# Layer 0 of an eight-core transformer kernel: six PSUM banks in the first key products, x transposed in pairs, value products moved ahead of the exchange of maxima

**Profile.** One profiled execution on the slowest core, in us unless ns is written; L12 is line 12 of the kernel. 1 busy time (PEld: TensorE's weight loads), 2 busy tenths in 40 slices (PEclk: granted clock), 3 DMA queues, 4 the chain that ended last, 5 costly groups with the idle time before them and its releaser, 6 DMA issues.

```text
span 331.8 us, 4815 instructions; the slowest of 8 cores (328.7 to 331.8 us)
## 1 busy us (share of the span) xinstructions
PE 303.3 (91%) x1863; PEld 178.4 (54%) x1863; DVE 150.4 (45%) x299; ACT 137.2 (41%) x302; POOL 56.1 (17%) x68
## 2 busy tenths in 40 slices
PE   7888999966989889899899999998999999999996
PEld 2666887643544634344445555445866665544552
DVE  0648826657445192334775588512430275030000
ACT  3534436756342747424876446502223243300210
POOL 1415300665014020004441100000000000000000
PEclk9988999999699999999999999999999999999889
DMA  7999991006999680499876656443000199955600
GB/s 182 257 323 307 321 352 68 3 2 163 315 335 326 254 250 2 134 278 307 282 245 213 194 188 190 116 170 95 0 3 1 34 298 320 338 200 174 174 0 32
DMA packets 12599, 61.76 MB, mean 186 GB/s; under 512 B 1440, under 2 KB 2208, under 8 KB 7328
## 3 DMA queue, kind: packets, MB, share of 16 engines
q1 hardware_dynamic: 12576, 61.45, 58.6%
HBM read 60.65 MB, written 0.26 MB: 184 GB/s over the span
## 4 chain that ended last, share of the span: by engine, by line
PE 67%; DVE 13%; ACT 6%; issue 4%; DMA 4%; SPq 3%; POOL 2%; DVEq 0%; ACTq 0%
PE psum L340 45%; ACT area_a L1044 5%; DMA area_b<-x_dram 4%; PE psum L422 4%; DVE area_a L1524 3%; PE psum L508 2%; PE psum L438 2%; PE psum L731 2%; SPq L917 2%; PE psum L718 1%; DVE ln_stats L1428 1%; DVE l_m L1525 1%; PE psum L848 1%; DVE area_b L1535 1%; PE psum L681 1%
## 5 line engine op out<-in xcount | busy, mean ns | idle before, releaser
L1044 ACT ACTIVATE area_a<-psum 128x512 f32<-128x512 f32 (+5 forms) x129 | 51.6, 426 | 106.5 <-PE psum L340 56.9
L340 PE MATMUL psum<-ring,area_a 128*128 128x512 f32 (+2 forms) x114 | 52.4, 600 | 1.4 <-DVE area_a L1598 1.0
L340 PE MATMUL psum<-ring,xT 128*128 128x512 f32 (+2 forms) x100 | 41.5, 561 | 0.6 <-ACT xT L1044 0.6
L340 PEld LDWEIGHTS psum<-ring,area_a 128*128 128x128 f32 (+1 forms) x114 | 20.8, 192 | 23.4 <-issue 22.6
L971 POOL TENSOR_TENSOR ln_rstd<-ln_ve,minus_half 128x1 f32<-128x1 f32 (+1 forms) x11 | 7.0, 632 | 151.7 <-DVE ln_ve L1430 151.7
L340 PE MATMUL psum<-area_a,xT 128*128 128x512 f32 (+3 forms) x68 | 27.2, 546 | 1.5 <-ACT xT L1044 1.5
L340 PEld LDWEIGHTS psum<-ring,xT 128*128 128x128 f32 x100 | 18.5, 193 | 17.1 <-issue 12.6
L340 PE MATMUL psum<-area_ar 128*128 128x512 f32 x96 | 24.7, 414 | 3.1 <-DVE area_ar L1456 3.1
L1448 DVE SCALAR_TENSOR_TENSOR X<-psum,tanh_g,X 128x512 f32<-128x512 f32 x6 | 4.5, 751 | 45.0 <-PE psum L340 43.1
L422 PE MATMUL psum<-area_ar 128*128 128x512 f32 x96 | 24.1, 399 | 0.1
L340 PEld LDWEIGHTS psum<-area_ar 128*128 128x128 f32 x96 | 18.7, 201 | 8.2 <-POOL area_ar L966 4.4
(11 more groups left out here) (166 smaller groups left out, 428.6 us busy)
## 6 DMA issues: line engine op xcount, KB each, us to landing
ring<-stream_dram SPq DMA_DIRECT2D x25, 1024.0 KB, 10.5
area_a<-stream_dram SPq DMA_DIRECT2D x10, 1024.0 KB, 9.1
area_b<-f_dram SPq DMA_DIRECT2D x6, 1024.0 KB, 15.1
ring<-stream_dram SPq DMA_DIRECT2D x5, 768.0 KB, 5.4
area_b<-ctx_dram SPq DMA_DIRECT2D x8, 256.0 KB, 7.4
area_a<-stream_dram SPq DMA_DIRECT2D x2, 768.0 KB, 5.2
area_b<-f_dram SPq DMA_DIRECT2D x2, 704.0 KB, 12.1
area_b<-l0w_dram SPq DMA_DIRECT2D x4, 256.0 KB, 7.4
```

The lines of the kernel that those rows point to most:

```text
L340: mm = nc.tensor.matmul(dst, lhs, rhs, start=first and n == 0, stop=last and n == len(terms) - 1)
L1044: return nc.scalar.activation(dst, src, function, **kw)
```

**Starting point.**

| what | value |
|---|---|
| time, median of 3 runs | 332.94 us (331.64 to 342.07) |
| the profiled execution's own time | 333.62 us |
| span of its slowest core (core 3) | 331.8 us |
| spans of the eight cores | 328.7 to 331.8 us |
| TensorE matmul busy | 303.3 us (91%) |
| VectorE, ScalarE, GpSimd busy | 150.4, 137.2, 56.1 us |
| mean DMA rate | 186 GB/s |
| chain that ended last, by engine | PE 67%, DVE 13%, ACT 6%, DMA 4% |

**Reference program.**

```python
def _L0_xattn_ref(q, v, k, Wq, bq, Wk, bk, Wv, bv, head_num):
    ...
    Q = proj(q, Wq, bq)
    K = proj(k, Wk, bk)
    V = proj(v, Wv, bv)
    scores = jnp.einsum('bqd,bkd->bqk', Q, K) / jnp.sqrt(jnp.asarray(hd, jnp.float32))
    attn = jax.nn.softmax(scores, axis=0)
    res = jnp.einsum('bqk,bkd->bqd', attn, V)
    ...
...
x = x + jnp.tanh(g_xattn[0]) * _L0_xattn_ref(_layernorm(x, axis=-1), ctx_4096, ctx_4096, L0_xattn_Wq, L0_xattn_bq, L0_xattn_Wk, L0_xattn_bk, L0_xattn_Wv, L0_xattn_bv, 16)
```

**Change tried.** The first loop of key products runs six tiles instead of four, the two of feature tile 2 in the banks of the ring gemm. The transposes of x then run two and two, with the two remaining key tiles between. ScalarE's and VectorE's evictions and high parts are reordered to suit. All four value chunks are multiplied before the product that swaps the maxima; before, the last one came after it. One product whose result nobody reads (SUM_WARM) stands ahead of the sums, in the bank that the sums then overwrite.

```diff
--- before.py
+++ after.py
@@ -44,6 +44,7 @@
 RING, RING_MORE = 4, 2
 SLOTS = RING + RING_MORE
 START_WARM = 4
+SUM_WARM = 1
 LN_WARM = {1: 0, 2: 0, 3: 0, 4: 0, 5: 0, 6: 0, 7: 4}
 L2_LAG = 5
 MAGIC = 1.5 * 2.0 ** 23
@@ -314,6 +315,10 @@
             hi, lo = (xa_hi, xa_lo) if t < T // 2 else (ctx_hi, ctx_lo)
             return tuple(a[:, :, t * P:(t + 1) * P] for a in (hi, lo))
+        def l0_key_ring(ht):
+
+            return quad if ht < 2 else gemm
+
         def l0_score_ring(ht, r):
             return ((quad,) * 4, (turn, turn, quad, quad), (quad, quad, turn, turn), (quad, quad, gemm, gemm))[ht][r]
@@ -389,15 +394,15 @@
                 mm = nc.tensor.matmul(psum[:, turn.banks[0], :], xn[:, 0, 0:P], xn[:, 0, :], start=True, stop=True)
             mm.then_inc(zeros_read, 1)
-            first = [(ht, half) for half in range(2) for ht in range(2)]
-            dsts = [quad.fill(pe, ("l0k", *at)) for at in first]
+            first = [(ht, half) for half in range(2) for ht in range(3)]
+            dsts = [l0_key_ring(ht).fill(pe, ("l0k", ht, half)) for ht, half in first]
             for kc in range(KC):
                 pe.wait_ge(wk_ready, kc + 1)
-                for dst, at in zip(dsts, first):
-                    pe.wait_ge(ctx_ready, 2 * kc + at[1] + 1)
-                    mm = product(dst, l0_terms(ctx_hi, ctx_lo, wk_hi, wk_lo, kc, *at), kc == 0, kc == KC - 1)
+                for dst, (ht, half) in zip(dsts, first):
+                    pe.wait_ge(ctx_ready, 2 * kc + half + 1)
+                    mm = product(dst, l0_terms(ctx_hi, ctx_lo, wk_hi, wk_lo, kc, ht, half), kc == 0, kc == KC - 1)
                     if kc == KC - 1:
-                        mm.then_inc(quad.ready, 1)
+                        mm.then_inc(l0_key_ring(ht).ready, 1)
             def l0_keys(ht, half):
                 dst = gemm.fill(pe, ("l0k", ht, half))
@@ -429,7 +434,7 @@
                 dst = [l0_score_ring(ht, r).fill(pe, ("l0s", ht, r)) for r in range(4)]
                 for t in range(T):
                     if t % 4 == 0:
-                        (quad if ht < 2 else gemm).copied(pe, ("l0k", ht, t // 4))
+                        l0_key_ring(ht).copied(pe, ("l0k", ht, t // 4))
                         gemm.copied(pe, ("l0q", ht, t // 4))
                     for r in range(4):
                         part = slice(32 * r, 32 * r + 32)
@@ -453,13 +458,11 @@
                 steps(scores)
                 steps(queries)
-            l0_keys(2, 0)
             pe.wait_ge(ident_in, 16)
             l0_turn(0)
             l0_turn(1)
-            l0_keys(2, 1)
+            l0_keys(3, 0)
             l0_turn(2)
-            l0_keys(3, 0)
             l0_turn(3)
             l0_keys(3, 1)
             l0_turn(4)
@@ -493,14 +496,12 @@
             steps(last_scores, T // 2)
             l0_values(range(0, 1))
             steps(last_scores)
-            l0_values(range(1, KC))
+            l0_values(range(1, KC + 1))
             swapped = turn.fill(pe, "l0ms")
             pe.wait_ge(mx_ready, 1)
             nc.tensor.matmul(swapped[:, 0:S], swap, l0_mx[:, :], start=True, stop=True).then_inc(turn.ready, 1)
-            l0_values(range(KC, KC + 1))
-
-
             dst = quad.fill(pe, "l0sum")
+            keep_warm(dst, SUM_WARM)
             for r in range(4):
                 pe.wait_ge(l0_exp, PAIRS - 2 + r + 1)
                 p = PAIRS - 2 + r // 2
@@ -1120,25 +1121,29 @@
                 evacuate(ring_, key, l0_k[:, ht, half * HALF:(half + 1) * HALF], ring_.filled(act, key), ACT.Identity, bias=param("bk")[:, ht:ht + 1])
             act.wait_ge(params_in, 16)
+            def wq_round(i):
+                act.wait_ge(wq_in_sem[i], 16)
+                for kc in (2 * i, 2 * i + 1):
+                    copy(wq_hi[:, kc, :], wq_in[:, kc, :]).then_inc(wq_hi_done, 1)
+
             l0_keys(quad, 0, 0)
-            l0_keys(quad, 0, 1)
+            wq_round(0)
+            l0_keys(quad, 1, 0)
             l0_hi(0)
             l0_hi(1)
-            for kc in range(KC):
-                act.wait_ge(wq_in_sem[kc // 2], 16)
-                copy(wq_hi[:, kc, :], wq_in[:, kc, :]).then_inc(wq_hi_done, 1)
+            wq_round(1)
             l0_hi(2)
-            l0_keys(quad, 1, 0)
-            l0_keys(quad, 1, 1)
             l0_hi(3)
+            l0_keys(gemm, 3, 0)
+            l0_keys(quad, 0, 1)
             copy(tanh_g[:, :], param("gates"), ACT.Tanh).then_inc(tanh_ready, 1)
-            l0_keys(gemm, 3, 0)
             l0_keys(gemm, 3, 1)
             l0_hi(4)
             l0_hi(5)
             l0_queries(0, 0)
             l0_hi(6)
             l0_hi(7)
+            l0_keys(quad, 1, 1)
             l0_queries(1, 0)
             l0_queries(0, 1)
             l0_first(0)
@@ -1485,16 +1490,16 @@
             dve.wait_ge(zeros_read, 1)
             l0_norm(0)
             l0_norm(1)
+            l0_keys(2, 0)
             inverse(1)
             l0_norm(2)
             l0_lo(0)
             l0_norm(3)
             l0_lo(1)
-            l0_keys(2, 0)
+            l0_keys(2, 1)
             l0_stats(4)
             l0_stats(5)
             l0_lo(2)
-            l0_keys(2, 1)
             inverse(2)
             l0_norm(4)
             l0_lo(3)
```

**Forecast.** Layer 0 was taken as bound by TensorE with VectorE close behind. Gains of 1.4 us (keys) and 1.5 us (maxima and sums) made 2.9 us off some 332.4 us: 329.5 us, range 327.3 to 332.3.

**Outcome.** New time over old: 1.0588, so slower.

| what | before | after |
|---|---|---|
| time of every execution of the first comparison, us | 332.94, 331.64, 342.07, 341.48 | 352.21, 351.50, 348.13, 351.42 |
| median, us | 337.21 | 351.46 |
| span of the slowest core in the trace, us | 331.8 | 350.4 |
| span of the other cores in the trace, us | 328.7 to 331.7 | 337.4 to 347.7 |

The change made the kernel slower: the ratio of after to before is 1.0588 (95% interval 1.0485 to 1.069).

What follows compares the result with a forecast made beforehand.

Steps and rivals of the forecast that it cites:

- The step that failed: Around the exchange of maxima: the fourth value product and the unread product fill TensorE idle times and delay nothing.
- the first idle time: TensorE's 1.84 us idle between scores and exchange; the fourth value product was to end there near 79.8 us.
- The first half: Layer 0 keys with six banks: up to 2.9 us of TensorE work leaves the path; counted at 1.4 us.
- the twelve extra passes: Key tile (2,1): its twelve passes, about 3 us before, come ahead of the first transposes.
- VectorE's wait for GpSimd: Layer 0 start: the 1.04 us wait for GpSimd's root is mainly what VectorE gets back.
- The second half: Maxima and sums: if the clock holds, sums end by about 86.9 instead of 89.8 us; counted at 1.5 us.
- The rival named: Clock falls anyway and a 0.7 us key eviction delays the transposes: near 333.3 us; no chance of its own given.
- the chance of 0.02: Whole kernel: the chance given to ending slower by over 2%; within 2% got 0.95.

Runs made afterwards that it cites:

- the first half alone: Changed kernel keeping six banks and paired transposes, with value products and sums as before: 331.67, 342.56, 341.93 and 340.18 us.
- the second half alone: Kernel before plus all value products ahead of the exchange and one unread product ahead of the sums: 340.64, 347.59, 351.32, 348.13 and 349.12 us.

**Why the prediction was wrong.**

The main cause of the measured outcome is the fourth value product, moved into one block with the other three ahead of the exchange of maxima. With that block, in most executions a pair of neighbouring cores has a late entry: it runs at a granted clock of 0.81 from 81 to 83 us on, for about 160 us. The kernel takes 346 us or more then; call such an execution late. Two late executions were traced and both show this; the others are told by their times, and in 4 of 22 the slowest core's mean clock (0.817 to 0.875) says that it was low for longer. With nothing but that product put back behind the exchange, the otherwise changed kernel took 338.95 us in the median instead of 351.46, with no run over 341.8 us. With a fourth real product, whose result nobody reads, added to the block of the kernel before, and nothing else, it took 347.84 us; with that product on zeros 341.0 us; without it 341.8 us. Over all kernels that were tried, 22 of 25 executions with four real products in the block were late, and 1 of 67 with three. What in the chip ties the product to the clock stays open.

The step that failed says of the fourth value product that it "moves into the first idle time", and of it and the unread product: "Neither delays anything." As TensorE time it was free, and the idle time ahead of the exchange did fall from 1.84 to 0.98 us. The sum had no term for what the product would do to the clock over the next 160 us. The clock was in the sum only as a fall to 0.50 that denser work prevents; that denser work can itself bring a lower clock wasn't in it, though the trace before had stretches at 0.81 on six cores from about 17 us on.

How 160 us of low clock become 10 or 20 us depends on where they lie. In the changed kernel's trace, core 0 ran at 0.81 from 14.6 us on (an early entry) and reached the exchange at 82.00 us; core 2 ran at 1.00 from 16.5 us on, but for 3.4 us at 0.50, and reached it at 82.04 us, though it had started its first key product only 1.3 us later (10.36 against 9.03 us). Up to the exchange TensorE waits for others often enough to hide most of the slower clock. Behind it there is little to hide in: from 180 to 240 us TensorE is busy 59.6 of 60 us on core 2. In the executions of the changed kernel an undisturbed core, with a mean clock of 0.97 or more, took 325 to 330 us, one with an early entry 337 to 340 us, one with a late entry 346 to 350 us.

Part of the measured ratio of 1.0588 is luck of the sample. It compares with executions of the kernel before of 331.64 and 332.94 us, and the forecast, too, counted from 332.4 us. But 30 of that kernel's 36 executions took 340.6 us or more, nearly all with a pair whose spans (337 to 343 us) and mean clock (near 0.905) are those of an early entry. Their median over all is 341.9 us, and against that the change costs 2.8%. The early entries are not its doing: the kernel before and the first half alone have them as well.

The other steps, one by one:

- The first half was counted at 1.4 us. It gave nothing. From the first key product to the first scores, eight undisturbed cores took 36.6 to 37.6 us with the first half alone, and 36.9 and 37.4 us before (cores 1 and 0, the two without a stretch at 0.81 there). Fourteen undisturbed cores with the old start, in the traces of the second half alone and of the kernel before with the fourth product on zeros, took 34.4 to 38.3 us, with a median of 35.8 beside 36.8 us: if anything, the new start is slower. The forecast had the twelve extra passes fit ahead of the first transposes at no cost, and take at least 1.4 us off what follows them. Counted from the first key product, the first transposes began after 16.4 to 18.1 us with the first half alone, against 17.0 and 16.6 us before; from there to the first scores it took 18.8 to 20.3 us, against 20.4 us. What one part gave the other took. VectorE's wait for GpSimd did shrink, from 1.04 to 0.2 us. Its wait for the first transposes was 1.80 us on four of the eight cores with the first half alone and 0.6 us or none on the others; before, it ran from 0.43 to 3.54 us from core to core. So which wait took the gain isn't shown.
- The second half was counted at 1.5 us of 2.9 at stake, if the clock holds at 1.00. What a held clock is worth was nearly right: with the last value product put back and the unread product kept, the undisturbed cores 4 and 5 had the clock at 1.00 from 78 to 90 us and took 6.66 us from the exchange to the reduction of the sums; before, the eight cores took 7.8 to 9.4 us, all with a fall to 0.50. That is worth 1.2 to 2.7 us. That the second half makes the clock hold was right in part only. With the second half alone, one of six undisturbed cores kept 1.00 and took 6.66 us; five fell for 3.4 us and took 7.8 to 7.9 us. In the changed kernel's own trace no core was at 1.00 all through, and they took 7.1 to 8.4 us.
- Neither gain reached the end of the kernel. Undisturbed cores took 327.25 us in the median with the change (16 spans), 326.65 us with the second half alone (20), 327.1 us with the first half alone (26) and 326.9 us before (172). So the 2.9 us were not there either where the clock was left alone. With the last value product put back they took 326.3 us (76), and its five executions without a long stretch at 0.81 took 329.2 to 332.4 us, beside 330.3 to 333.9 us in four of the kernel before: a gain of about 0.6 us by the cores, if any.
- The rival named, that the clock falls to 0.50 all the same and VectorE's new order delays the transposes by 0.7 us, was put near 333.3 us (0.7 us on 332.4 makes 333.1). It has the wrong clock and the wrong size. The range ended at 332.3 us, and the chance of 0.02 for slower by over 2% was far too small.

**What to carry to other kernels.**

Filling an idle time of TensorE isn't free just because nothing waits for it. Here, with the same kernel on all eight cores, a block of four dense float32 products in place of three brought, in most executions, a late stretch of about 160 us at a granted clock of 0.81, and the kernel took about 10 us more. Whether it happens with fewer cores at work wasn't tried. So after such a move read the granted clock of every core over the whole span, not the stage alone. Judge it over several executions and by pairs of cores. A filler on zeros kept TensorE busy in the same place without the loss: of 11 executions of the kernel before with a fourth product on zeros none took over 344.2 us, and the median was 341.0 us. But it gained nothing clear of noise either, beside 341.8 us without it.

**What the runs showed of the hardware.**

The granted clock had three values in these traces: 1.00 (2.4 GHz), 0.50 (1.2 GHz) and 0.81. The last comes in stretches that neighbouring cores (0 and 1, 2 and 3, 4 and 5, 6 and 7) enter and leave within about 0.3 us of each other in all of them. The long ones lasted 158.4 to 163.4 us over all traces, falls to 0.50 of up to 6.8 us counted in, with TensorE waiting for others for part of the time or busy 59.6 of 60 us, and began near 14 to 20 us or at 81 to 83 us. The short ones, in the trace of the kernel before, lasted 4.9 to 15.1 us; one pair, in the changed kernel with its unread product on zeros, had a second stretch of 25 us near its end.

The Trainium skill, "TensorE: Matmul & The Clock Gate", section "Part 1: The HAM clock gate", tells of a peak-current limiter that takes a whole die to 13/16 of the clock once three of its cores run dense matmuls, holds it while the load lasts, and isn't set off by all-zero operands. The level agrees with the 0.81 here, and the part on zeros agrees with the runs: none of 11 executions with the fourth product of the block on zeros took 346 us or more, against five of six with real operands. The extent differs: here pairs went down alone. In the trace of the kernel before with the fourth real product, cores 0 and 1 had the stretch and took 337.4 and 338.1 us, beside six cores at 324.9 to 328.4 us without one. Two executions look like a whole die: cores 0 to 3 at 355.6 to 360.0 us and a mean clock of 0.84 in the one of 361.9 us of the kernel before, and cores 4 to 7 at 366.1 to 368.6 us and 0.81 to 0.83 in the one of 370.4 us with the fourth real product. The hold differs too: it lasted about 160 us in idle and busy times alike, and ended while TensorE was still fully busy. For this chip the measurements decide.

Open stays why the step from three products to four matters at this place. Another run of four such products (3.60 us, at 100.4 us in the trace of the kernel before) set nothing off. What is special at 80 us may be the transfers that start again there (DMA share 0.25 from 70 to 80 us, 0.98 from 80 to 90 us), or the light work of the scores ahead of it. Neither was tried. That a current limit is at work is argued from the zeros and not measured as a current. One execution of the kernel before in 36 took 361.9 us, so a heavy loss isn't wholly absent there.
